# The four remaining first hidden layers as block products, with gate and up of all eight tiles inside the attention's steps

### Which function is being tuned?

```python
xn = layernorm(x)
# network: 256 -> 1024 -> 1024 -> 1024 -> 256, ternary weights
h = silu(xn @ w1.T * w1_s) * (xn @ w2.T * w2_s)      # gate and up
h = gelu(h @ h1.T * h1_s)                            # first inner layer
h = gelu(h @ h2.T * h2_s)                            # second inner layer
net = h @ w3.T * w3_s
# attention: convolutions, linear attention with rotation, out projection,
# layer norm, an MLP 256 -> 1024 -> 256
x = x + attention(xn) + net
```

### What was edited?

The network's first inner layer becomes block products for all eight tiles, so there are eight runs of 224 matmuls for each inner layer. Gate and up of all eight tiles become the units inside the attention: 64 units of one kind, 8 matmuls each. Step -1 takes 8, each later step of the first half takes 3, and the three steps ahead of the second half's first MLP take the other 26. ScalarE and VectorE no longer split the gated result there: it is stored to memory and loaded again ahead of its run. The gate and up weights (4 pieces) stay on chip in `wgu` for the whole attention, in place of a ring that was refilled from memory. The pieces of the first inner layer are no longer staged at the start; the sums of their blocks are made by GpSimd in place, from step 7 of the first half on. There are three checks of weight bits with a branch in place of four. The loops over block runs on ScalarE and VectorE are one loop over 16 runs, in the order that the last seven runs had before.

```diff
--- before.py
+++ after.py
...
-STREAM = 12
-PIECES = STREAM + KH + 2
-
+GATED = KH // 2
+LATER = 2 * KH + 2
+UNITS = KH * TILES
...
+LAYER_RUNS = TILES
+RUNS = 2 * LAYER_RUNS
...
-FRONTED = 4
...
-FRONT_ROOM = [(("p", P1_STEPS[0], "first"), 2, 1), (("p", P1_STEPS[0], "after_a1"), 1, 1),
...
-              (("p", P1_STEPS[0], "after_a2"), 1, 1),
-              (("p", P1_STEPS[0], "after_back1"), 2, 1), (("p", P1_STEPS[0], "after_back2"), 2, 0)] + \
-             [(("p", i, place), gates, hidden) for i in P1_STEPS[1:]
-              for place, gates, hidden in (("after_a1", 1, 1), ("after_a2", int(i in (0, 1, 2, 3, 7, 8)), 0), ("after_q", int(i != 2), 1 + (i == 0)),
-                                           ("after_back1", 1, 1), ("after_back2", int(i in (3, 7)), 0))] + \
-             [(("e", i, place), gates, hidden) for i in range(-3, 0)
-              for place, gates, hidden in (("after_den", 4 if i == -3 else 2, 2 if i == -3 else 1), ("after_z", 2, 1), ("after_num1", 2, 1),
-                                           ("after_num2", 2, 1), ("after_back", 2, 1))]
+FRONT_ROOM = [(("p", P1_STEPS[0], "first"), 2), (("p", P1_STEPS[0], "after_a1"), 1), (("p", P1_STEPS[0], "after_a2"), 1),
+              (("p", P1_STEPS[0], "after_back1"), 2), (("p", P1_STEPS[0], "after_back2"), 2)] + \
+             [(("p", i, place), units) for i in P1_STEPS[1:]
+              for place, units in (("after_a1", 1), ("after_a2", 0), ("after_q", 1), ("after_back1", 1),
+                                   ("after_back2", 0))] + \
+             [(("e", i, place), units) for i in range(-3, 0)
+              for place, units in (("after_den", 2), ("after_z", 2), ("after_num1", 2), ("after_num2", 2),
+                                   ("after_back", 2))]
 
...
+        xg = [place(f"xg{i}", [P, 2, KC, TOK], RG + 8192 * i, F32R) for i in range(2)]
+        xg_hi, xg_lo = ([buf[:, 1 - i] for buf in xg] for i in range(2))
+        xg_raw = [lo.bitcast(F32) for lo in xg_lo]
+        silu1 = place("silu1", [P, 2, TOK], RG + 16384)
+        hout = [place(f"hout{i}", [P, TOK], RG + 20480 + 2048 * i) for i in range(HOUT)]
+        wgu = place("wgu", [P, GATED, PIECE], RG + 28672, F32R)
+        stage = place("stage", [P, GATED, PIECE], RG + 45056)
...
+            def load_h(t, half):
+
+                if t == 0:
+                    front_done(sp)
+                    sums_kept(sp)
+                    sp.wait_ge(s["checked"], checks_before("sums", HB - 1) + 2)
+                elif half == 0:
+                    sp.wait_ge(s["u_lo"], NP * (t - 1) + 1)
+                    sp.wait_ge(s["x_f"], 4 * (t - 1) + 3)
                 else:
-                    sp.wait_ge(s["u_lo"], X_BEFORE + NP * last + 6)
-                    sp.wait_ge(s["x_f"], 4 * last + 4)
+                    sp.wait_ge(s["u_lo"], NP * (t - 1) + 6)
+                    sp.wait_ge(s["x_f"], 4 * (t - 1) + 4)
+                if t >= LAYER_RUNS:
+                    for i in range(len(RESULTS)):
+                        sp.wait_ge(s["h_saved"][i], H_BEFORE + 16 * (t - LAYER_RUNS + 1))
                 part = slice(half * HB, (half + 1) * HB)
-                sp.dma_start(uf[:, part, :], h_s[j][:, part, :]).then_inc(s["h_in"][half], 16)
...
+                if i == E_STEPS[-2]:
 
                     sp.wait_ge(s["g_prod"], TILES)
-                    sp.wait_ge(s["h_taps"], 2 * TILES)
-                    for n in range(KH // 2):
-                        sp.dma_start(wgu[:, n, :].bitcast(F32), w_s[n]).then_inc(s["wf_in"], 16)
-                    load_xg(FRONTED, xg2)
                     load_block(0, 0)
+                    load_h(0, 0)
+                    load_h(0, 1)
+                    load_block(0, 1)
+                    load_block(0, 2)
                 front("e", i, "after_den")
...
 
+            sp.wait_ge(s["i_fc1"], KH * TILES)
+            load_block(0, 3)
+            load_block(0, 4)
             sp.wait_ge(s["i_fc2"], TILES)
-            for p in range(3, NP):
-                load_block(0, p)
...
-            for t_ in range(BLOCK_RUNS - 1):
+            load_h(1, 0)
+            for t_ in range(LAYER_RUNS):
...
+            def late_sums(u, buf, checks):
+
+                pool.wait_ge(s["checked"], checks)
+                a11, a12, a21, a22 = (buf[:, i // 2, i % 2 * TOK:(i % 2 + 1) * TOK] for i in range(4))
+                before = len(IN_PLACE) * u
+                pool.tensor_tensor(a22, a21, a22, ALU.add).then_inc(s["s_sum"], 1)
+                pool.tensor_tensor(a21, a11, a21, ALU.subtract).then_inc(s["s_sum"], 1)
+                pool.wait_ge(s["s_sum"], before + 1)
+                pool.tensor_tensor(a11, a22, a11, ALU.subtract).then_inc(s["s_sum"], 1)
+                pool.wait_ge(s["s_sum"], before + 3)
+                pool.tensor_tensor(a12, a12, a11, ALU.subtract).then_inc(s["s_sum"], 1)
+
+            def sums_at(*where):
+                if where in RAW_CHECKED:
+                    u = RAW_CHECKED[where]
+                    late_sums(u, late[u % 2], checks_before("raw", u) + 2)
...
+                if j >= 2:
+                    e.wait_ge(s["up_mm"], KH * (j - 1))
+                e.copy(xg_hi[j % 2], mid(xh[0]) if j == 0 else xg_raw[j % 2]).then_inc(s["xg_hi"], 1)
 
             def front(*where):
                 for n in FRONT.get(where, ()):
-                    j, hidden, m, g = unit(n)
-                    if hidden:
-                        e.wait_ge(s["h1_mm"], g + 1)
-                        e.wait_ge(s["h_saved"][m % HOUT], 16 * (g // HOUT))
-                        e.activation(hout[m % HOUT], front_bank[bank_use(n) % 3], ACT.Gelu, scale=par("h1_s", m)) \
-                            .then_inc(s["h1_gelu"], 1)
-                        if m == 3 and j + 1 < FRONTED:
-                            high_of_xg(j + 1, xg1_hi, xg1)
-                    else:
-                        e.wait_ge(s["gate_mm"], g + 1)
-                        e.wait_ge(s["gated"], max(g - 1, 0))
-                        e.wait_ge(s["h_saved"][2 + m % 2], 16 * (KH // HOUT) * j)
-                        e.activation(silu1[:, m % 2, :], front_bank[bank_use(n) % 3], ACT.Silu, scale=par("w1_s", m)) \
-                            .then_inc(s["silu_d"], 1)
-                        if j == 0 and m >= 1:
-                            high_of_u(m - 1)
-                        if j == 0 and m == KH - 1:
-                            high_of_u(m)
+                    j, m = divmod(n, KH)
...
+            for t_ in range(RUNS):
+                r, more = t_ - LAYER_RUNS, t_ + 1 < RUNS
                 keep_first(t_)
                 if more:
                     high_part(t_ + 1, 0)
                     high_part(t_ + 1, 1)
                 gelu_block(t_, 0)
-                high_of_result(r, 0)
+                if r >= 0:
+                    high_of_result(r, 0)
                 if more:
                     high_part(t_ + 1, 2)
                     high_part(t_ + 1, 3)
...
-                    j, hidden, m, g = unit(n)
-                    if not hidden:
-                        e.wait_ge(s["up_mm"], g + 1)
-                        e.wait_ge(s["silu_d"], g + 1)
-                        e.wait_ge(s["u_hi"], max(g - 1, 0))
-                        e.wait_ge(s["u_lo"], max(g - 1, 0))
-                        e.scalar_tensor_tensor(out=full1[:, m % 2, :], in0=front_bank[(bank_use(n) + 1) % 3],
-                                               scalar=par("w2_s", m), in1=silu1[:, m % 2, :],
-                                               op0=ALU.mult, op1=ALU.mult).then_inc(s["gated"], 1)
-                        e.wait_ge(s["gated"], g + 1)
-                        e.wait_ge(s["h1_mm"], KH * j)
-
-                        if j == 0:
-                            check_half(m)
-                        if j > 0:
-                            e.tensor_copy(u1_hi[:, m, :], full1[:, m % 2, :]).then_inc(s["u_hi"], 1)
+                    e.wait_ge(s["up_mm"], n + 1)
+                    e.wait_ge(s["silu_d"], n + 1)
+                    if n >= HOUT:
+                        e.wait_ge(s["u_saved"][n % HOUT], 16 * (n // HOUT))
+                    e.scalar_tensor_tensor(out=hout[n % HOUT][:], in0=front_bank[(2 * n + 1) % 3],
+                                           scalar=par("w2_s", n % KH), in1=silu1[:, n % 2, :],
+                                           op0=ALU.mult, op1=ALU.mult).then_inc(s["gated"], 1)
...
+            combine(0, 1)
+            low_part(0, 0)
+            low_part(0, 1)
+            combine(0, 2)
+            low_part(0, 2)
+            combine(0, 3)
+            low_part(0, 3)
+            combine(0, 4)
...
-                    if m in (2, 3):
-                        check_late2(t_, m - 2)
-                combine(t_, 1)
-                gate_up(j, 5)
-                low_part(t_, 0)
-                gate_up(j, 6)
-                low_part(t_, 1)
-                gate_up(j, 7)
-                combine(t_, 2)
...
-                    low_part(t_ + 1, 0)
```

(139 more changed lines are left out.)

721 lines of the change are left out of this document (242 added, 479 removed).

### Where does the old version spend its time?

One profiled execution on the slowest core, in us unless ns is written; L12 is line 12 of the kernel. 1 busy time (PEld: TensorE's weight loads), 2 busy tenths in 40 slices (PEclk: granted clock), 3 DMA queues, 4 the chain that ended last, 5 costly groups with the idle time before them and its releaser, 6 DMA issues.

```text
span 1037.1 us, 17189 instructions
## 1 busy us (share of the span) xinstructions
PE 1003.7 (97%) x6628; PEld 900.4 (87%) x6628; DVE 750.3 (72%) x965; ACT 603.2 (58%) x875; POOL 239.8 (23%) x221
## 2 busy tenths in 40 slices
PE   3999999999999999999999999999999999999998
PEld 3778887888777788888899989989999999999998
DVE  6884688544647869988876586876878977877665
ACT  4778667667526375566655555555547554665444
POOL 3344255232603100000000131331301322112210
PEclk9999999999999999999999999999999999999999
DMA  8989715868686645534302773325593323222310
GB/s 309 415 251 341 242 67 204 299 186 246 216 336 205 206 140 201 183 102 155 130 21 82 262 266 102 102 82 183 179 380 132 123 82 123 92 82 84 111 42 22
DMA packets 68802, 181.20 MB, mean 175 GB/s; under 512 B 5056, under 2 KB 26176, under 8 KB 65088
## 3 DMA queue, kind: packets, MB, share of 16 engines
q1 hardware_dynamic: 68720, 180.08, 50.2%
HBM read 122.39 MB, written 66.06 MB: 182 GB/s over the span
## 4 chain that ended last, share of the span: by engine, by line
PE 70%; DVE 6%; issue 4%; ACT 3%; DMA 1%; POOL 0%; DVEq 0%; ACTq 0%
PE pr L2295 43%; PE pr L207 13%; PE pr L2491 9%; PE pr L2442 1%; DVE xp_lo L2023 1%; DMA h_s<-u 1%; PE pr L200 1%; PE pr L2273 1%; PE pr L193 1%; ACT u L1448 1%; DVE x L1574 1%; PE pr L2435 0%; PE pr L2424 0%; DMA h_s<-silu 0%; DVE u L2029 0%
## 5 line engine op out<-in xcount | busy, mean ns | idle before, releaser
L2295 PE MATMUL pr<-xp_hi,wb 128*128 128x256 f32 x1344 | 315.7, 280 | 1.9 <-DVE u L2029 0.9
L2295 PE MATMUL pr<-xp_lo,wb 128*128 128x256 f32 x1344 | 315.0, 279 | 0.0
L2295 PEld LDWEIGHTS pr<-xp_hi,wb 128*128 128x128 f32 x1344 | 252.0, 187 | 4.0 <-issue 4.0
L2295 PEld LDWEIGHTS pr<-xp_lo,wb 128*128 128x128 f32 x1344 | 253.2, 188 | 0.0
L2295 PE MATMUL pr<-u_hi,ring 128*128 128x512 f32 x256 | 102.4, 400 | 1.8 <-POOL u_lo L952 1.0
L2295 PE MATMUL pr<-u_lo,ring 128*128 128x512 f32 x256 | 100.0, 391 | 0.0
L1432 ACT CAST xp_hi<-tf 128x1024 fp32r<-128x1024 f32 x48 | 50.3, 1048 | 56.3 <-PE pr L2295 19.9
L2023 DVE TENSOR_TENSOR xp_lo<-tf,xp_hi 128x1024 fp32r<-128x1024 f32 x48 | 61.8, 1288 | 19.5 <-ACT xp_hi L1432 19.4
L2491 PE MATMUL pr<-wf_hi,h_hi 128*128 128x256 f32 x256 | 74.5, 291 | 0.0
L2491 PE MATMUL pr<-wf_lo,h_hi 128*128 128x256 f32 x256 | 71.5, 279 | 0.0
L2491 PE MATMUL pr<-wf_hi,h_lo 128*128 128x256 f32 x256 | 71.4, 279 | 0.0
(11 more groups left out here) (232 smaller groups left out, 2491.0 us busy)
## 6 DMA issues: line engine op xcount, KB each, us to landing
ring<-w_s SPq DMA_DIRECT2D x42, 512.0 KB, 7.4
uf<-h_s SPq DMA_DIRECT2D x16, 1024.0 KB, 5.2
wb<-s_s SPq DMA_DIRECT2D x8, 1024.0 KB, 9.4
wb<-w_s SPq DMA_DIRECT2D x6, 1024.0 KB, 10.6
vw<-v_s SPq DMA_DIRECT2D x8, 514.0 KB, 7.6
xt<-x SPq DMA_DIRECT2D x8, 512.0 KB, 6.6
xn_s<-xh SPq DMA_DIRECT2D x8, 512.0 KB, 8.4
stage<-w_gated SPq DMA_DIRECT2D x2, 2048.0 KB, 13.3
```

Source lines behind the costliest of these rows:

```text
L2295: return e.matmul(bank, w.bitcast(dt), v_.bitcast(dt), start=first, stop=last, skip_group_check=True)
```

### How long did it take before?

| what | value |
|---|---|
| time, median of 3 runs | 1039.66 us (1038.39 to 1040.2) |
| span of the profiled execution | 1037.1 us |
| PE busy | 1003.7 us (97%), 6628 matmuls |
| PEld busy | 900.4 us (87%) |
| DVE busy | 750.3 us (72%) |
| ACT busy | 603.2 us (58%) |
| POOL busy | 239.8 us (23%) |
| attention's first half, then its second half, then the runs | from the start to about 297 us, to about 600 us, to the end |

### What did the forecast say?

The prediction took TensorE to bound the kernel nearly everywhere. From 1039.7 us it took 5 for matmuls, added 4 for new waits, took 2 at the start and 1 for fewer switches: about 1035.5 us, range 1026 to 1047.

### Faster or slower?

Change in run time: +5.8%.

The changed kernel takes 1099.65 us (median of 4 runs, 1097.09 to 1101.78) against 1039.59 us before: 1.058 times as long, 95% interval 1.056 to 1.060. That is 60 us slower, where 4 us faster was forecast.

What follows compares the result with a forecast made beforehand.

Steps and rivals of the forecast that it cites:

- Matmuls removed less matmuls added is about 5 us, and certain: Whole kernel: 512 matmuls of 512 columns removed, 109 us, 896 of 256 columns added, 104 us; about 5 us less.
- First-half steps shrink from 27 to 22 or 23 us, with 3 to 5 us of new waits: Attention's first half: less unit work shortens each step, VectorE and ScalarE at about 80% of it, 3 to 5 us short waits.
- The runs hide their work: Later block runs: VectorE about 75% busy, their work hidden as in the second-layer runs.
- 1 to 3 us less at the start: Kernel start, TensorE waiting 12.1 and 7.0 us for first tiles: fewer weight checks and loads save 1 to 3 us.
- The strongest way to the other side: First half: handshakes between VectorE, ScalarE and TensorE bind steps at 24 to 25 us, adding 15 us; chance of slower 0.28.

Runs made afterwards that it cites:

- the short readers: The changed kernel with silu and the product of a unit taking 8 of 512 columns, but for the first 2 and 4 units: 1092.03 us.
- four units in a step: The changed kernel with four units in each first-half step in place of three, and 16 units, not 26, at the head: 1088.01 us.
- the thinned kernel before: The kernel before with the low-part half of the first inner layer's matmuls of tiles 0 to 3 left out: 1030.43 us, beside 1042.89 us.

### Why was the prediction wrong?

**The main cause.** The change takes TensorE work out of a stage whose length TensorE does not set and puts more of it into a stage that TensorE holds. Up to the first matmul of the attention's MLP, TensorE lost 256 matmuls of 512 columns, 58 us, and the time to there went from 376.2 to 373.0 us. The runs behind the attention got 896 matmuls of 256 columns for 256 of 512, and went from 441.4 to 505.1 us. The sum is the 60 us. In the first half it is the attention's own chains through ScalarE, VectorE and GpSimd that set the length. This was shown with the kernel before: with nothing but half of its hidden-layer matmuls left out, 58 us, it reached the MLP only 8.8 us sooner and was 12.5 us faster in all (1030.43 against 1042.89 us). In the changed kernel 87 us of matmuls fewer saved 10.6 us (1089.09 us), and 58 us more cost 20.5 us (1120.15 us). In the three head steps that follow, a second cause comes on top, the number of new units and what stands ahead of their readers; it is told below.

**"Matmuls removed less matmuls added is about 5 us, and certain".** This step failed. The count was right, the use of it was not. The two sums stand in different stages, and a sum over the kernel holds only where TensorE is the bound in both. Before, a first hidden layer in the attention was cheap filler: the 58 us of it that could be taken away were worth 9 to 12. In the runs every matmul costs its full 0.117 us, and 896 of them are 105 us. The size was also off a little: 24 matmuls counted in a window of 5 us were read as 0.213 us each, where neighbours in that window are 0.227 us apart, so the balance is 116 - 105 = 11 us in favour of the change, and about 72 us were lost against it.

**"First-half steps shrink from 27 to 22 or 23 us, with 3 to 5 us of new waits".** This step failed too. A first-half step is read from one first transpose of xnt to the next (the last column is the wait ahead of it). The first, two middle ones and the last of the eight in the changed kernel:

```profile
26.98 1.33 PE L168 MATMUL pr<-identity,xnt 128*128 128x128 f32 x5 [5.65 <-ACT xnt L991]
147.06 0.44 PE L168 MATMUL pr<-identity,xnt 128*128 128x128 f32 x2 [0.84 <-ACT xnt L991]
173.76 0.33 PE L168 MATMUL pr<-identity,xnt 128*128 128x128 f32 x1 [2.16 <-ACT xnt L991]
200.30 0.33 PE L168 MATMUL pr<-identity,xnt 128*128 128x128 f32 x1 [0.95 <-ACT xnt L991]
```

and the same of the kernel before:

```profile
26.63 1.75 PE L193 MATMUL pr<-identity,xnt 128*128 128x128 f32 x7 [5.65 <-ACT xnt L1070]
156.47 0.33 PE L193 MATMUL pr<-identity,xnt 128*128 128x128 f32 x1 [0.36 <-ACT xnt L1070]
185.19 0.33 PE L193 MATMUL pr<-identity,xnt 128*128 128x128 f32 x1 [0.34 <-ACT xnt L1070]
214.22 0.27 PE L193 MATMUL pr<-identity,xnt 128*128 128x128 f32 x1
```

Over the seven steps between the first and the last, a step took 24.8 us after, against 26.8 us before: 2.0 us less, where 4 to 5 were forecast. TensorE's idle time in the first half grew by 17 us. The prediction took 18 us of busy time of VectorE and ScalarE in a step as a sign of room. Busy time is no floor for engines that hand one tile to each other in fixed order: the trace of one step shows 8.2 us from the norm's input to its output through four engines, with ScalarE busy all the while, and TensorE with 6.0 us of work to put under it. The sign was there before the change: of the 7.0 us that PE waited for xnt, 5.6 lay at the first tile, but in two later steps that were full of filler it already waited 0.34 and 0.36 us, so matmuls taken out there would show as a wait.

**The head of the second half.** The sum had no term for it, and it lost most: 79.2 us before with 0.5 us of idle time, 98.3 us after with 20.9, though it has 11 us less of matmuls (26 units of 8, 208 matmuls, in place of 8 of 8 and 12 of 16, 256). That the 11 us were not saved is as in the first half: the kernel before with half of its hidden-layer matmuls left out still took 75.8 us here. The 19 us of growth are not the attention's old chains, since that run had them too. Units stand in pairs at five places of a step, each has now a reader on ScalarE and one on VectorE, and the readers stand in queues behind other work. Moving ten units into the first half shortened the head by 16.4 us and saved 11.6 us in all (1088.01 us), while 35 us of matmuls fewer in the same 26 units shortened it by 13.2 us only. Cutting the readers' own time to almost nothing left 15.5 of 20.4 us of TensorE's waits for them, and saved 7.6 us in all (1092.03 us). Buffers for their stores were no cause: with twice as many the kernel took 1099.03 us.

The longest wait of the head, 5.4 us, has a cause of its own. VectorE takes two of the checks of weight bits (acc) ahead of the products of two units (hout), and TensorE waits for those:

```profile
295.00 4.50 DVE L1464 SCALAR_TENSOR_TENSOR acc<-late,acc 128x1024 int32<-128x1024 int32 x2
299.42 1.40 DVE L1568 SCALAR_TENSOR_TENSOR hout<-pr,prm,silu 128x512 f32<-128x512 f32 x2
300.30 0.77 PE L2064 MATMUL pr<-xg,wgu 128*128 128x512 f32 x1 [5.39 <-DVE hout L1568]
```

The change put four such checks, 6.7 us, into the head; the kernel before has none there. That wait stayed at 4.9 us with the short readers and at 5.5 us with four units in a step. No run moved the checks, so what they cost in all was not measured.

**The clock.** It stood in no term of the sum. Before, PE's granted clock was 1.00 in every stage. After, it is 0.97 in the first half and 0.88 at the head, and the drops stand behind PE's waits. This stretch of the changed kernel lies in the runs, just behind a wait of 3.8 us, and shows both levels, 256-column matmuls 0.21 us apart (1.2 GHz) and then 0.12 us (2.4 GHz):

```profile
833.49 0.41 PE L2064 MATMUL pr<-xp_lo,wb 128*128 128x256 f32 x1
833.70 0.41 PE L2064 MATMUL pr<-xp_hi,wb 128*128 128x256 f32 x1
...
837.84 0.28 PE L2064 MATMUL pr<-xp_hi,wb 128*128 128x256 f32 x1
837.95 0.28 PE L2064 MATMUL pr<-xp_lo,wb 128*128 128x256 f32 x1
```

Ahead of the MLP the 55 us of missing gain are 38 us more of idle time (14.7 to 52.5 us), and some 17 us by which TensorE's remaining work takes longer. Those 17 us are the balance that is left, by estimate mostly the clock: means of 0.97 over 255 us and of 0.88 over 98 us are about 39 us at half clock, which cost at most 19 us. The Trainium skill, "TensorE: Matmul & The Clock Gate", section "What's actually happening", states that an idle TensorE has the half clock as its default and that activity releases it; the trace agrees, with 0.21 us and then 0.12 us between matmuls behind a wait. Lost clock may also be why 52 us of unit matmuls fewer shortened nothing in the first half (278.4 against 274.7 us): its chains pass through TensorE, which had a mean clock of 0.84 there. No run separates the two.

**"The runs hide their work".** Nearly. They took 17 us more than the 46.7 us of added matmuls. 8.6 us are idle time (14.9 against 6.3), mostly waits in the first and in the ninth run: 7.0 us for a result sum (u), 3.8 us the longest, and 2.6 us for p1s. A part is the lower clock behind those waits (0.95 from 592 to 655 us). And 256-column matmuls came 170 us / 1439 = 118.1 ns apart in a stretch without a gap, against 116.5 ns before, 6.6 us over 4096 of them.

**"1 to 3 us less at the start".** This did not come: TensorE waited 12.4 us for the first tiles where it had waited 12.1, and 5.65 us for the first xnt in both.

**The strongest way to the other side**, handshakes between the engines that keep a step at 24 to 25 us and the kernel at 1047 us, had the mechanism of the first half and its size: a step took 24.8 us. The total was 53 us short of the measured one, because neither this way nor the forecast had a term for the head, the clock or the idle time of the runs, and both took the removed matmuls at their full price.

What stays open: why the 256-column matmuls of the runs are 1.6 ns further apart. All kernels made from the changed one have it, the thinned kernel before does not (1459 in 170 us, as before). How the 17 us ahead of the MLP divide between the clock and other causes was not measured by itself, nor how the growth of the head divides between the units and the weight checks. No run shortened a chain itself, so that this would shorten a step is argued from the traces.

### What carries over to other kernels?

Before moving work of the busiest engine between stages, price it in each stage by itself: a matmul that fills a gap of a chain is worth a fraction of its duration (9 to 12 of 58 us here), one in a stage without gaps all of it. A 97% busy engine does not show that a stage is bound by it; taking some of its work out and looking whether the time follows does, and short waits that are already there in some steps point to it. Busy shares of 65% on the other engines are no sign of room when they pass each tile around in fixed order: ScalarE, 62% busy between 100 and 275 us, was busy for 8.13 of the 8.16 us of the chain. So read the chain of one step before promising a shorter one, and look at what else moved into the queues, as the weight checks did here.

### What did the runs show of the hardware?

The granted clock fell again and again in mid-kernel behind short waits of TensorE. Behind one of 3.8 us it fell in the runs; behind one of 2.2 us, which ended at 173.76 us in the first half, it was 0.50 from 175 to 177 us. The losses add: with 52 us fewer of matmuls in the first half (38 units x 6 x 0.227 us) the clock had a mean of 0.84 there, and the half was 3.7 us longer (278.4 against 274.7 us). In reverse, 58 us of extra matmuls brought the clock ahead of the MLP from 0.97 and 0.88 back to 0.99 and 0.97 and cost only 20.5 us.
